# Wv^T Wo^T product moved from the middle of the K'x loop to the start of the kernel, with float32 first loads and contiguous operands

### What is the reference?

```python
# per core: x is (4096, 1024); all weights 1024 x 1024
q = softmax(x @ Wq, axis=-1)          # over channels
k = softmax(x @ Wk, axis=-2)          # over the 4096 rows
v = x @ Wv
ctx = (k.T @ v) / sqrt(64)
y = (q @ ctx) / 1024
h = layernorm(x + y @ Wo + bo)
h_prev = h shifted by one row, first row zero
xr = mu_r * h + (1 - mu_r) * h_prev;  xk = mu_k * h + (1 - mu_k) * h_prev
out = layernorm(h + sigmoid(xr @ W_r.T) * (relu(xk @ W_k.T) ** 2 @ W_v.T))
```

### What does the change do?

P is computed first, in two passes of 64 matmuls over the eight PSUM banks: pass one makes rows 0 to 511 of P, block by block of the contraction, and pass two rows 512 to 1023. Wv^T, Wo, x^T of window 0 and Wk come as float32 by SyncE's queue and are cast on ScalarE (Wv^T, x^T) and VectorE (Wo, Wk). K'x of window 0 then runs channel by channel like the others, and G follows K'x by four steps instead of two, with eight buffers of kn instead of two. All operands are stored in DRAM in the order in which a partition reads them. wq is loaded one window earlier, and wr no longer waits for P. Semaphores, the names of bank functions and the host's reordering are left out of the diff.

```diff
     def dram_in(name, shape):
         return nc.dram_tensor(name, shape, F32, kind="ExternalInput").ap()
-    xT_h = dram_in("xT", [D, N])
-    x_h = dram_in("x", [N, D])
-    wq_h = dram_in("wq", [D, D])
-    wk_h = dram_in("wk", [D, D])
-    wavT_h = dram_in("wavT", [D, D])
-    wo_h = dram_in("wo", [D, D])
-    wrT_h = dram_in("wrT", [D, D])
-    wkT_h = dram_in("wkT", [D, D])
-    wvT_h = dram_in("wvT", [D, D])
+    xT_h = dram_in("xT", [NW, 128, 8 * T])
+    x_h = dram_in("x", [NW, 128, NT * D])
+    wk_h = dram_in("wk", [128, 8 * D])
+    wq_h = dram_in("wq", [128, 8 * D])
+    wavT_h = dram_in("wavT", [128, 8 * D])
+    wo_h = dram_in("wo", [128, 8 * D])
+    wrT_h = dram_in("wrT", [128, 8 * D])
+    wkT_h = dram_in("wkT", [128, 8 * D])
+    wvT_h = dram_in("wvT", [128, 8 * D])
     bo_h = dram_in("bo", [D])
     mur_h = dram_in("mur", [D])
     muk_h = dram_in("muk", [D])
 ...
     xt = [bf(f"xt{i}", 144 + 8 * i, 8 * T) for i in range(2)]
     p_sb = bf("p_sb", 160, 8 * D)
     kx = [bf(f"kx{i}", 176 + i, T) for i in range(8)]
-    kn = [bf(f"kn{i}", 184 + i, T) for i in range(2)]
+    kn = [bf(f"kn{i}", 184 + i, T) for i in range(8)]
+    xt_f = [f32(f"xt_f{i}", 4 * i, 2 * T) for i in range(4)]
+    wa_f = [[f32(f"wa_f{h}{i}", 48 + 16 * h + 2 * i, 512) for i in range(8)] for h in range(2)]
+    wk_f = [f32(f"wk_f{c}", 48 + 4 * c, D) for c in range(8)]
+    wo_f = [f32(f"wo_f{i}", 96 + 4 * i, D) for i in range(8)]
     xw = [f32(f"xw{i}", [96, 112, 80][i], NT * D) for i in range(3)]
     xr = [bf(f"xr{i}", [128, 168.25][i], 8 * T) for i in range(2)]
 ...
                 e.dma_start(out=out_h[w * T + t * 128:w * T + (t + 1) * 128, :],
                             in_=xw[w % 3][:, t * D:(t + 1) * D]).then_inc(sto[w % 3], 16)
+        for h in range(2):
+            for i in range(8):
+                e.dma_start(out=wa_f[h][i][:],
+                            in_=wavT_h[:, (8 * h + i) * 512:(8 * h + i + 1) * 512]
+                            ).then_inc(l_wa[h][i], 16)
+                if h == 0:
+                    e.dma_start(out=wo_f[i][:], in_=wo_h[:, i * D:(i + 1) * D]
+                                ).then_inc(l_wo[i], 16)
+        for i in range(4):
+            e.dma_start(out=xt_f[i][:], in_=xT_h[0][:, 2 * i * T:2 * (i + 1) * T]
+                        ).then_inc(l_first[i], 16)
+        for c in range(8):
+            if c % 4 == 0:
+                e.wait_ge(cwa, 8 * (c // 4 + 1))
+            if c == 4:
+                e.wait_ge(l_x0[0], 16)
+            e.dma_start(out=wk_f[c][:], in_=wk_h[:, c * D:(c + 1) * D]).then_inc(l_wk[c], 16)
         e.wait_ge(kmm, 16)
         e.dma_start(out=mur[:], in_=mur_h.rearrange("(c p) -> p c", p=128),
                     allow_slow_non_contiguous=True).then_inc(lsm, 16)
 ...
     def gpsimd_program(e):
         def load_xt(w):
-            e.dma_start(out=xt[w % 2][:].rearrange("p (c n) -> p c n", c=8),
-                        in_=xT_h.rearrange("(c p) n -> p c n", p=128)[:, :, T * w:T * (w + 1)]
-                        ).then_inc(l_xt[w % 2], 16)
+            e.dma_start(out=xt[w % 2][:], in_=xT_h[w]).then_inc(l_xt[w % 2], 16)
         def load_xn(w):
-            e.dma_start(out=xn[w % 2][:].rearrange("p (t d) -> p t d", t=NT),
-                        in_=x_h.rearrange("(a p) d -> p a d", p=128)[:, NT * w:NT * (w + 1), :]
-                        ).then_inc(l_xn[w % 2], 16)
+            e.dma_start(out=xn[w % 2][:], in_=x_h[w]).then_inc(l_xn[w % 2], 16)
         def load_w(dst, src, done):
-            e.dma_start(out=dst[:].rearrange("p (k m) -> p k m", k=8),
-                        in_=src.rearrange("(k p) m -> p k m", p=128)).then_inc(done, 16)
-        for i in range(8):
-            e.dma_start(out=xt[0][:, i * T:(i + 1) * T], in_=xT_h[i * 128:(i + 1) * 128, 0:T]
-                        ).then_inc(l_first[i], 16)
-            e.dma_start(out=wk[:, i * D:(i + 1) * D], in_=wk_h[i * 128:(i + 1) * 128, :]
-                        ).then_inc(l_first[i], 16)
-        load_xn(0)
-        load_xt(1)
+            e.dma_start(out=dst[:], in_=src).then_inc(done, 16)
         e.memset(id_b[:], 1.0).then_inc(ini, 1)
         e.memset(id_f[:], 1.0).then_inc(ini, 1)
         e.memset(mhalf[:], -0.5).then_inc(ini, 1)
 ...
                         channel_multiplier=1).then_inc(ini, 1)
         e.affine_select(id_f[:], id_f[:], [[-1, 128]], ALU.is_equal, 0.0, base=0,
                         channel_multiplier=1).then_inc(ini, 1)
+        e.wait_ge(l_wk[2], 16)
+        for i in range(2):
+            e.dma_start(out=xn[0][:, 2 * i * D:2 * (i + 1) * D],
+                        in_=x_h[0][:, 2 * i * D:2 * (i + 1) * D]).then_inc(l_x0[i], 16)
+        e.wait_ge(l_wk[6], 16)
+        load_xt(1)
         load_xn(1)
         for w in range(2, NW):
             e.wait_ge(kmm, 8 * (w - 1))
             load_xt(w)
             e.wait_ge(gmm, 16 * (w - 1))
             load_xn(w)
-            if w == 2:
-                load_w(wavT, wavT_h, l_wav)
-                load_w(wo, wo_h, l_wo)
+            if w == 3:
+                load_w(wq, wq_h, l_wq)
             elif w == 4:
-                load_w(wq, wq_h, l_wq)
                 load_w(wv2, wvT_h, l_wv2)
             elif w == 5:
-                e.wait_ge(pmm, 16)
                 load_w(wr, wrT_h, l_wr)
             elif w == 6:
                 load_w(wk2, wkT_h, l_wkf)
 ...
     def tensor_program(e):
-        def k_first():
-            for i in range(8):
-                e.wait_ge(l_first[i], 32)
-                for c in range(8):
-                    m = e.matmul(bank(c), wk[:, i * D + 128 * c:i * D + 128 * (c + 1)],
-                                 xt[0][:, i * T:(i + 1) * T], start=(i == 0), stop=(i == 7))
-                    if i == 7:
-                        m.then_inc(kmm, 1)
         def k_step(s):
             w, c = s // 8, s % 8
-            if c == 0:
+            if w == 0:
+                e.wait_ge(cwk, c + 1)
+            elif c == 0:
                 e.wait_ge(l_xt[w % 2], xt_loaded(w))
-            if s < 10:
-                e.wait_ge(tev, s - 1)
+            if s == 0:
+                e.wait_ge(pea, 5)
+            elif s == 1:
+                e.wait_ge(pev, 5)
             else:
                 e.wait_ge(kex, s - 1)
             for i in range(8):
-                m = e.matmul(bank(k_bank(s)), wk[:, i * D + 128 * c:i * D + 128 * (c + 1)],
+                if s == 0 and i % 2 == 0:
+                    e.wait_ge(cxt, i // 2 + 1)
+                m = e.matmul(bank(s % 2), wk[:, c * D + 128 * i:c * D + 128 * (i + 1)],
                              xt[w % 2][:, i * T:(i + 1) * T], start=(i == 0), stop=(i == 7))
             m.then_inc(kmm, 1)
         def k_transpose(s):
+            e.wait_ge(kex, s + 1)
             if s == 0:
                 e.wait_ge(ini, 5)
-            e.wait_ge(kex, s + 1)
-            if s >= 2:
+                e.wait_ge(pea, 6)
+            elif s == 1:
+                e.wait_ge(pev, 6)
+            else:
                 e.wait_ge(tev, s - 1)
             for t in range(NT):
-                m = e.transpose(bank_bf(t_bank(s))[:, t * 128:(t + 1) * 128],
+                m = e.transpose(bank_bf(2 + s % 2)[:, t * 128:(t + 1) * 128],
                                 kx[s % 8][:, t * 128:(t + 1) * 128], id_b[:])
             m.then_inc(tmm, 1)
         def g_step(s):
             w, c = s // 8, s % 8
-            if c == 0:
-                e.wait_ge(l_xn[w % 2], 16 * (w // 2 + 1))
+            if s == 0:
+                e.wait_ge(l_x0[0], 16)
+            elif c == 0 and w:
+                e.wait_ge(l_xn[w % 2], xn_loaded(w))
             e.wait_ge(tev, s + 1)
-            if s in (P_STEP - 2, P_STEP - 1):
-                e.wait_ge(pev, 14 if s == P_STEP - 2 else 16)
-            elif s >= 2:
+            if s < 2:
+                e.wait_ge(pea, 7 + s)
+                e.wait_ge(pev, 7 + s)
+            else:
                 e.wait_ge(gac, 2 * (s - 1))
-            else:
-                e.wait_ge(kex, 8)
             for h in range(2):
                 for t in range(NT):
-                    m = e.matmul(bank(4 + 2 * (s % 2) + h), kn[s % 2][:, t * 128:(t + 1) * 128],
+                    if s == 0 and h == 0 and t == 2:
+                        e.wait_ge(l_x0[1], 16)
+                    m = e.matmul(bank(4 + 2 * (s % 2) + h), kn[s % 8][:, t * 128:(t + 1) * 128],
                                  xn[w % 2][:, t * D + 512 * h:t * D + 512 * (h + 1)],
                                  start=(t == 0), stop=(t == NT - 1))
                 m.then_inc(gmm, 1)
         def p_product():
-            e.wait_ge(l_wav, 16)
-            e.wait_ge(l_wo, 16)
-            for q in range(16):
-                r, h = q // 2, q % 2
-                if q < 4:
-                    e.wait_ge(gac, 2 * (P_STEP - 3) if q < 2 else 2 * (P_STEP - 2))
-                else:
-                    e.wait_ge(pev, q - 3)
+            for hh in range(2):
                 for i in range(8):
```

(165 more changed lines are left out.)

### Where does the old version spend its time?

How to read it: one execution, slowest core, us unless ns; L and a number is a source line. 1 busy time by engine, 2 the same in 40 slices (tenths; PEclk the granted TensorE clock), 3 DMA queues, 4 the chain that set the end, 5 groups by cost and what they waited for, 6 DMA issues and landing times.

```text
span 939.9 us, 13698 instructions; the slowest of 8 cores (934.5 to 939.9 us)
## 1 busy us (share of the span) xinstructions
PE 891.0 (95%) x4416; PEld 424.9 (45%) x4416; DVE 597.2 (64%) x1004; ACT 378.3 (40%) x825; POOL 60.8 (6%) x94
## 2 busy tenths in 40 slices
PE   5699999999999979799999999999999999989995
PEld 1244444444444434445445445445444444435442
DVE  0366660466666266767767768778767777776754
ACT  0333443344444302536426435435434444417442
POOL 5010010010000000000100100100000000000000
PEclk9799999999999999899999999999999999999998
DMA  9969999299531951400450470380180181012022
GB/s 125 145 96 163 131 135 168 36 147 150 77 45 23 177 159 32 59 1 1 73 197 1 54 216 1 43 227 1 35 219 17 23 196 50 19 28 90 1 90 90
DMA packets 73668, 83.19 MB, mean 89 GB/s; under 512 B 37632, under 2 KB 54016, under 8 KB 73600
## 3 DMA queue, kind: packets, MB, share of 16 engines
q0 software_dynamic: 28368, 39.85, 30.6%
q1 hardware_dynamic: 45232, 42.48, 16.0%
HBM read 97.00 MB, written 16.78 MB: 121 GB/s over the span
## 4 chain that ended last, share of the span: by engine, by line
PE 85%; DVE 4%; DMA 4%; issue 3%; POOL 1%; ACT 1%; SPq 1%; ACTq 0%; DVEq 0%; POOLq 0%
PE pd L389 12%; PE pd L526 12%; PE pd L492 12%; PE pd L471 11%; PE pd L361 10%; PE pd L556 10%; PE pd L545 10%; PE pd L508 3%; PE pd L404 3%; DMA wk_sb<-wk 2%; DMA xw<-x 2%; PE pd L372 2%; DVE xw L876 1%; SPq L209 1%; ACT kx L620 1%
## 5 line engine op out<-in xcount | busy, mean ns | idle before, releaser
L389 PE MATMUL pd<-xn,kn 128*128 128x512 bf16 x512 | 123.2, 385 | 4.0 <-ACT kn L630 4.0
L492 PE MATMUL pd<-m_sb,qT 128*128 128x512 bf16 x512 | 117.2, 389 | 7.4 <-ACT qn L664 3.4
L545 PE MATMUL pd<-wr_sb,xr 128*128 128x512 bf16 x512 | 121.0, 379 | 0.0
L556 PE MATMUL pd<-wv_sb,ka 128*128 128x512 bf16 x512 | 120.9, 379 | 0.0
L471 PE MATMUL pd<-wq_sb,xq 128*128 128x512 bf16 x512 | 112.3, 379 | 1.0 <-DVE xw L847 1.0
L526 PE MATMUL pd<-xk,wk_sb 128*128 128x512 bf16 x512 | 112.0, 379 | 0.0
L361 PE MATMUL pd<-xt,wk_sb 128*128 128x512 bf16 x448 | 105.7, 379 | 0.0
L792 DVE SCALAR_TENSOR_TENSOR g_acc<-g_acc,al,pd 128x512 f32<-128x512 f32 x112 | 83.5, 747 | 14.8 <-PE pd L389 1.7
L713 ACT ACTIVATE th<-pd 128x512 f32<-128x512 f32 x64 | 38.5, 601 | 130.5 <-PE pd L545 130.5
L775 DVE TENSOR_REDUCE nmt<-pd 128x1 f32<-128x512 f32 x56 | 38.7, 692 | 80.3 <-PE pd L361 80.3
L630 ACT ACTIVATE kn<-pd 128x512 bf16<-128x512 bf16 x64 | 38.2, 599 | 112.4 <-PE pd L372 112.4
(11 more groups left out here) (79 smaller groups left out, 968.8 us busy)
## 6 DMA issues: line engine op xcount, KB each, us to landing
xw<-x SPq DMA_DIRECT2D x32, 512.0 KB, 7.5
out<-xw SPq DMA_DIRECT2D x32, 512.0 KB, 4.6
xn<-x POOLq DMA_DIRECT2D x8, 1024.0 KB, 12.5
xq<-xT POOLq DMA_DIRECT2D x8, 1024.0 KB, 11.9
xt<-xT POOLq DMA_DIRECT2D x7, 1024.0 KB, 23.2
wk_sb<-wk POOLq DMA_DIRECT2D x8, 256.0 KB, 13.8
wavT_sb<-wavT POOLq DMA_DIRECT2D x1, 2048.0 KB, 24.9
wo_sb<-wo POOLq DMA_DIRECT2D x1, 2048.0 KB, 36.9
```

What stands on the lines that cost most here:

```text
L389: m = e.matmul(bank(4 + 2 * (s % 2) + h), kn[s % 2][:, t * 128:(t + 1) * 128], xn[w % 2][:, t * D + 512 * h:t * D + 512 * (h + 1)], start= ...
L492: m = e.matmul(bank(2 + h), qT[:, d * T + 128 * t:d * T + 128 * (t + 1)], m_sb[:, d * D + 512 * h:d * D + 512 * (h + 1)], start=(d == 0), ...
L545: m = e.matmul(bank(4 + j % 2), xr[w % 2][:, k * T + 128 * t:k * T + 128 * (t + 1)], wr[:, k * D + 512 * h:k * D + 512 * (h + 1)], start=( ...
L556: m = e.matmul(bank(6 + j % 2), ka[:, k * T + 128 * t:k * T + 128 * (t + 1)], wv2[:, k * D + 512 * h:k * D + 512 * (h + 1)], start=(k == 0 ...
```

### How fast was the old version?

| | us |
|---|---|
| two executions | 940.03, 1006.69 (median 973.36) |
| profiled execution | 941.47 |
| its span, slowest core (core 4) | 939.9 |
| spans of the cores | 934.5 to 939.9, granted clock 0.982 to 0.989 |
| TensorE matmul busy | 891.0 (95%) |
| VectorE busy | 597.2 (64%) |
| ScalarE busy | 378.3 (40%) |

### Did it help?

New time over old: 0.9966, so close to no change.

The changed kernel takes 937.28 us (median of 13 executions, 935.34 to 938.76), the kernel before 940.69 us beside it. The ratio is 0.9966, 95% interval 0.9957 to 0.9976: faster by 3.2 us (0.34% of 940.69), where 10 were forecast. Executions in which one die ran at a lower clock are left out of every ratio.

What follows compares the result with a forecast made beforehand. TensorE bounds the part before the transition, loads its start. K'x's start plus waits, 71 us less 24.3 us of work, is 47 against a break-even of 57: a gain of 10 from 940 us, so 930 us, range 920 to 939.

Steps and rivals of the forecast that it cites:

- That P would be hidden under the loads: Start: P's 27.8 us of gapless TensorE time leaves channel 32 and goes under the first loads.
- The 44: Start: K'x of window 0 starts near 44 us, after P's first pass ends near 27 and its second needs 13.8.
- When window 1 can start: Start: window 1 needs 18.9 MB landed, 61 us at 309 GB/s or 75 at 252; 71 us taken.
- the formula of the forecast: Start of K'x plus its later waits: 71 us less 24.3 us of work done by then, 47, set against 57.
- break-even of 57: Up to channel 32, before at 171.1 us: even if K'x's start and later waits sum to 57 us, beside 110.6 of work.
- The rate of the float32 loads: First loads: the float32 queue brings 309 GB/s, or 252 GB/s in the slower case.
- The prediction's strongest way to the other side: Start: chained loads empty the queues, pass one's short bursts run at half clock, window 1 starts at 85 us; 944 us.
- That the transition is not touched: Transition at 310 to 345 us, held up by loads of xw: no change.

Runs made afterwards that it cites:

- the four variants of the changed kernel: Changed kernel without Wk's wait for x (0.9971); with 48 P matmuls left out (0.9955); with x asked for earlier (0.9944); with 2.1 MB less loaded (0.9903).
- the kernel with x early: Changed kernel without Wk's wait for x, and x asked for once the second quarter of x^T has landed; ratio to the kernel before 0.9944.

### Why was the prediction right in direction and wrong in size?

The kernel took 937.3 us against 940.7, faster by 3.2 us by the ratio, where 10 were forecast. The main cause of the outcome: moving P to the front traded 27.8 us of TensorE work in the middle of the loop for a start that is bound by loads. P's 8.4 MB of float32 now stand ahead of everything K'x needs. Behind P come the eight channels of K'x of window 0, the first 512 rows, with G following four channels behind. There TensorE runs dry, at the first G product and at channel 4, on most cores for 3 to 5 us, and four of the eight cores also ran below full clock for a while after it. With 2.1 MB fewer ahead of that point and the same work on TensorE, those waits vanish and the kernel takes 931.6 us against 937.3; with 10.4 us of P's matmuls left out and all loads kept, the first q matmul starts where it did (288.9 us against 288.6).

**That P would be hidden under the loads: right.** P is gone from 143.5 to 171.3 us and ends at 46.3 us. Leaving out 48 of its matmuls did not make q start earlier. The first pass ended at 30.9 us where 27 was said, and pass two began 1.4 us later, as the first cast for it stands behind four evictions on ScalarE; K'x started at 46.2 us, not 44. The 44 was no sum: 27 plus the 13.8 us of pass two is 40.8, and 3 us more stood there without a term. The late start alone cost nothing against a forecast in which window 1, the next 512 rows, starts at 71 us: 46.2 plus the 24.3 us of work up to there is 70.5. (Up to there stand 7 transposes and not 8, so the work is 24.0 us.)

**When window 1 can start: the step that failed.** The prediction set one gate, all 18.9 MB landed at 71 us, and let everything ahead of it flow. Window 1 started at 77.6 us on the slowest core. The gate stood earlier, at channel 4. The 46.2 us plus 4 K'x, 3 transposes and one G product is 55.5; channel 4 started at 60.6, 5.1 us late: 3.8 us are waits that the rows name, the rest short gaps and six matmuls below full clock. At half clock the work up to channel 5 then took about 2.3 us more than at full. The gate that was forecast was late too: the last load for window 1, asked for at 63.2 us, landed at 74.0 and not at 71, but TensorE was not there yet. In the formula of the forecast, start plus waits is 77.6 - 24.3 = 53.3 against a break-even of 57, a gain of 3.7 us, and not 47 and a gain of 10. On that core q started at 290.3 us, 2.7 us before the 293.0 of the core from which the 57 was read; 0.77 us went again in a wait of the last G products for their accumulator. So the break-even of 57 us held to about a microsecond, and the term that was mis-sized is the wait behind P: 3 us in the forecast (47 less the start at 44), 7.4 us on the slowest core.

**The rate of the float32 loads was not the error.** From 10 to 42.5 us the queues wrote 301 to 329 GB/s in full float32, at or above the 252 to 309 assumed. The 15.2 MB that channel 4 needs would be there at 4 + 15.2/0.309 = 53 us. They came at 59.7. Between, the DMA share was 0.16 for 2.5 us, since x was asked for only when block 2 of Wk had landed. And x went through the casting queue, which wrote 120 to 131 GB/s of bfloat16 with full engines, some 250 GB/s read; its first half took 6.8 us, with block 4 of Wk waiting for it. The prediction's strongest way to the other side named this chain with half clock, but put window 1 at 85 us, 14 later than its forecast; on the slowest core it came at 77.6, about halfway. Taking out the chain is not the cure: with the waits removed and x asked for a little earlier the kernel was no faster (ratio to before 0.9971 against 0.9966), as the wait moved to x; with x asked for at about 39 us q started 2.1 us earlier (ratio 0.9944). Window 1 started at 75.9 us on the mean of the cores in the changed kernel and at 71.0 with 2.1 MB less to load; of these 4.9 us the better order of the same bytes gave back 2.1. No other order was tried.

The Trainium skill, "HBM Reference", section "Specifications", gives about 358 GB/s for a core when both cores of a pair stream. The float32 windows of the changed kernel's start, with all eight cores loading, stay below it (301 to 329 GB/s from 10 to 42.5 us on the slowest core).

**That the transition is not touched: wrong, and it helped.** The stretch from the first q matmul to the first of the attention output fell from 52.5 to 49.6 us on the mean of the cores. With the contiguous layout put alone into the kernel before it fell to 50.7 us, and the four variants of the changed kernel had 50.6 to 51.0. So most of it goes with the layout; where the last microsecond comes from is not shown. The layout alone, P left in the middle, took the time to 0.9983 of the kernel before, half of the whole gain, and in its profile q started 1.7 us earlier. The prediction gave the layout no term at all. What the reordering, with its float32 loads, added to the layout is 0.9966/0.9983: 1.6 us on the slowest core, and 2.6 us on the mean core of all executions (934.0 to 931.4). Against a forecast of 10 us from the reordering alone the miss is larger than the total shows, and the layout made up part of it by luck. The changed kernel with the old layout was not run, so that the two parts add up is assumed.

**The slowest core.** The sum was made for one core. Over all executions the mean core gained 4.9 us (936.3 to 931.4) and the slowest 3.7 (938.9 to 935.2); the 1.2 us between them no step of it had. A spread arises behind P, where each core waits for its own loads: one core has a single wait of 1.65 us there and starts q at 285.7 us, another waits 2.76 and 1.85 us and starts at 291.0. With 2.1 MB less to load q started within 1.1 us on all cores again, and the slowest span was 929.2 us.

What stays open: why the contiguous layout speeds the loads, whether by its fewer packets or by the addresses, was not separated, nor why the cores' loads land so unevenly. Whether x loaded as float32 and cast on an engine, like the other first loads, would take the waits away was not run.

### What carries over to other kernels?

When work is moved under the loads of the start, count the bytes that now stand ahead of each later consumer, tile by tile in the order in which the engine meets them, and not only ahead of the last one; the first tile that comes late sets the time, and half clock after it can add to the bill. Here the waits that order the loads cost nothing once 2.1 MB were gone, and taking them out with all bytes left gained nothing: look at the bytes first, then at the order. Where all cores wait for memory, forecast the slowest core: the gain of the mean does not reach the metric whole. And compare one profile with the other executions of its kernel before building on differences of 2 us.

### What did the runs show of the hardware?

- A casting load of 2.1 MB split in two, both halves asked for within 0.8 us: on the slowest core of the changed kernel the first landed after 6.8 us, the second after 10.7; over the eight cores the first took 5.5 to 7.8 us.
- With full DMA engines the casting queue wrote 120 to 131 GB/s of bfloat16 (47.5 to 55 us of the changed kernel), the plain queue 301 to 329 GB/s of float32 (10 to 42.5 us).
- The same 39.85 MB through the casting queue took 30.6% of the engines' time in 28,368 packets and 27.9% in 6,480. The ten microseconds behind the first xw load, in which the engines were full, wrote 204 GB/s instead of 163, and the casting load of 1 MB beside it landed after 9.5 to 11.5 us instead of 12.0 to 14.0.
- On core 1 of the changed kernel waits of 2.28 and 1.13 us in TensorE's work were followed by a granted clock of 0.50 at 60 to 65 us, when it had work again. On core 4 of the same execution waits of 2.94 and 1.91 us were not: the clock stayed at 1.00. Nor were two of 1.2 and 1.7 us in the kernel with x early. How long TensorE waits does not by itself tell which core loses its clock.
